# Transposing attention outputs by identity products on 64 rows, projecting with one full product per tile, and moving some waits and stores in an image tower

## The diff under test

The head outputs of a group were transposed by 4 transposes of 128x128, and projected by 16 products on 64 rows and 64 columns, each output tile summed over two halves. Now the transposes are 16 products with the identity on 64 rows, which write the two halves of the features below one another, and the projection is 4 products of 128x128, with the weight held as one 128x128 array. The products that turn the unit table into a row (t_row) go from t_route to t_l of the same round for the first block, with their reading by VectorE later in the round, and into another bank; t_route stands behind t_qv, and in the last round behind t_s. The output buffers of the chunks are three and have memory of their own; the store of a chunk is issued after the copy of a later chunk's rows. The last group's output is stored tile by tile. A memset on GpSimd at the start comes after the power step. Left out below: the list of semaphores, which gains y_st2.

```diff
@@ -45,6 +45,8 @@
             combine_after.append(max(at, combine_after[-1] + 1) if combine_after else at)
     SU = tuple({4: 5, 8: 10, 12: 14, 16: 20, 20: 24}[bt] for bt in BT)
     ROUTE_BANK = (0,) * (GROUPS - 3) + (1, 3, 5)
+    ROW_AT = tuple(7 if g < GROUPS - 4 else ROUTE_BANK[g] for g in LAST)
+    assert GROUPS - 4 not in LAST
     HP = 32
     VW = HD + 1
     VROW = 3 * 2 * VW + 64
...
@@ -120,7 +122,7 @@
         base = sb("base", [P, D])
         bias_b = sb("bias_b", [P, 2, D])
         wqv = sb("wqv", [P, 2 * D])
-        wp2 = sb("wp2", [P, 2, D])
+        wp = sb("wp", [P, D])
         selT = sb("selT", [P, E])
 
         hot = sb("hot", [P, 2, TILES, E], BF16)
...
@@ -156,8 +158,8 @@
         o = KR * GTOK
         hexT = arena_b[:, o:o + 2 * GTOK].rearrange("p (u t) -> p u t", u=2)
         o += 2 * GTOK
-        yb = arena_b[:, o:o + 2 * GTOK].rearrange("p (u t d) -> p u t d", u=2, t=GT)
         o += 2 * GTOK
+        yb = sb("yb", [P, 3, GT, D])
         assert o == 2 * 4 * GTOK
 
         def part(n):
...
@@ -248,8 +250,8 @@
                 patches(n)
             sp.dma_start(wqv[:, :], w_qv).then_inc(S["ld_attn"], 16)
             sp.dma_start(selT[:, :], sel_t).then_inc(S["ld_attn"], 16)
-            for b in range(2):
-                sp.dma_start(wp2[L * b:L * b + L, :, :], w_out).then_inc(S["ld_attn"], 16)
+            for k in range(2):
+                sp.dma_start(wp[L * k:L * k + L, :], w_out[:, k, :]).then_inc(S["ld_attn"], 16)
             sp.dma_start(keys_sb[:, :, :], keys).then_inc(S["ld_exp"], 16)
             sp.dma_start(values_sb[:, :, :], values).then_inc(S["ld_exp"], 16)
 
...
@@ -277,6 +279,12 @@
 
             def store_out(g):
 
+                if g == GROUPS - 1:
+                    for t in range(GT):
+                        sp.wait_ge(S["result_done"], GT * g + t + 1)
+                        sp.dma_start(out[g * GSEQ + 2 * t:g * GSEQ + 2 * t + 2].rearrange("b l d -> (b l) d"),
+                                     ob[:, g % OR, t]).then_inc(S[f"out_st{g % OR}"], 16)
+                    return
                 sp.wait_ge(S["result_done"], GT * (g + 1))
                 sp.dma_start(out[g * GSEQ:(g + 1) * GSEQ].rearrange("(t b) l d -> (b l) t d", b=2), ob[:, g % OR])\
                   .then_inc(S[f"out_st{g % OR}"], 16)
...
@@ -290,9 +298,9 @@
                 if combine_after[GT * g + GT - 1] + 4 >= CHUNKS:
                     store_out(g)
             for r in range(OR):
-                sp.wait_ge(S[f"out_st{r}"], 16 * GROUPS // OR)
-            sp.wait_ge(S["y_st0"], 16 * -(-CHUNKS // 2))
-            sp.wait_ge(S["y_st1"], 16 * (CHUNKS // 2))
+                sp.wait_ge(S[f"out_st{r}"], 16 * (GROUPS // OR + (GT - 1 if r == OR - 1 else 0)))
+            for u in range(3):
+                sp.wait_ge(S[f"y_st{u}"], 16 * ((CHUNKS + 2 - u) // 3))
 
         @block.gpsimd
         def _(pool):
...
@@ -310,10 +318,9 @@
             pool.iota(part_no[:, :], pattern=[[0, 1]], base=0, channel_multiplier=1,
                       allow_small_or_imprecise_dtypes=True).then_inc(S["c_pool"], 1)
 
-            pool.memset(a_tok[:, :, :, :, :].rearrange("p u t h x -> p (u t h x)"), 0.0).then_inc(S["tok_zero"], 1)
-
             pool.wait_ge(S["s_abs"], 1)
             pool.tensor_tensor(f_abs[:, :], f_abs[:, :], half[:, 0:6], ALU.pow).then_inc(S["s_powed"], 1)
+            pool.memset(a_tok[:, :, :, :, :].rearrange("p u t h x -> p (u t h x)"), 0.0).then_inc(S["tok_zero"], 1)
 
 
             def ln1_rstd(n):
...
@@ -376,8 +383,8 @@
                 if t in FIRST:
                     n = sum(SCH[:block_of(t) + 1])
                     pool.wait_ge(S["pos_y_done"], 2 * (block_of(t) + 1))
-                    pool.wait_ge(S["y_st0"], 16 * -(-n // 2))
-                    pool.wait_ge(S["y_st1"], 16 * (n // 2))
+                    for u in range(3):
+                        pool.wait_ge(S[f"y_st{u}"], 16 * ((n + 2 - u) // 3))
                 if t >= YR:
                     pool.wait_ge(S["result_done"], t - YR + 1)
                 gather(t, 0)
...
@@ -608,17 +615,17 @@
             def f_y(n):
 
                 act.wait_ge(S["y_in_psum"], n + 1)
-                if n >= 2:
-                    act.wait_ge(S[f"y_st{n % 2}"], 16 * (n // 2))
-                act.activation(yb[:, n % 2].rearrange("p t d -> p (t d)"), banks[Y_BANK][:, :], ACT.Copy)\
+                if n >= 3:
+                    act.wait_ge(S[f"y_st{n % 3}"], 16 * (n // 3))
+                act.activation(yb[:, n % 3].rearrange("p t d -> p (t d)"), banks[Y_BANK][:, :], ACT.Copy)\
                    .then_inc(S["y_copied"], 1)
 
             def store_chunk(n):
 
                 b, c = block_chunk(n)
                 act.wait_ge(S["y_copied"], n + 1)
-                act.dma_start(y_dram[b][c * GTOK:(c + 1) * GTOK, :].rearrange("(t p) d -> p t d", p=P), yb[:, n % 2])\
-                   .then_inc(S[f"y_st{n % 2}"], 16)
+                act.dma_start(y_dram[b][c * GTOK:(c + 1) * GTOK, :].rearrange("(t p) d -> p t d", p=P), yb[:, n % 3])\
+                   .then_inc(S[f"y_st{n % 3}"], 16)
             G = GROUPS - 1
             e_oT(G - 1)
             for r in range(4):
...
@@ -649,9 +656,9 @@
             for n in range(4, CHUNKS):
                 f_h(n)
                 f_y(n - 1)
-                store_chunk(n - 1)
                 if n + 2 < CHUNKS:
                     f_xT(n + 2)
+                store_chunk(n - 1)
             f_y(CHUNKS - 1)
             store_chunk(CHUNKS - 1)
 
...
@@ -914,8 +921,10 @@
 
             def d_etab(b):
 
-                bank = banks[ROUTE_BANK[LAST[b]] if LAST[b] != GROUPS - 4 else ROUTE_BANK[GROUPS - 3]]
+                bank = banks[ROW_AT[b]]
                 dve.wait_ge(S["tile_expert_ps"], b + 1)
+                if LAST[b] < GROUPS - 4:
+                    dve.wait_ge(S["sel_exp"], LAST[b] + 3)
                 dve.tensor_scalar(etab[0:1, b, 0], bank[0:1, 2 * P:3 * P], -1.0, None, ALU.add)\
                    .then_inc(S["tile_expert_done"], 1)
                 dve.tensor_copy(etab[0:1, b, 1], bank[0:1, 3 * P:4 * P]).then_inc(S["tile_expert_done"], 1)
...
@@ -925,8 +934,6 @@
                 ts = slice(GT * g, GT * g + GT)
                 bank = banks[ROUTE_BANK[g]]
                 dve.wait_ge(S["slots_ps"], g + 1)
-                if g - 1 in LAST and g <= GROUPS - 3:
-                    d_etab(LAST.index(g - 1))
                 if g in LAST:
                     dve.tensor_copy(count_f[:, :], bank[:, P:P + E]).then_inc(S["counts_read"], 1)
                 dve.tensor_tensor(prod[:, :, :, :], hot[:, :, ts, :],
...
@@ -1043,6 +1050,8 @@
                 if g == 0:
                     ln1_stats(GROUPS - 3)
                     ln1_stats(GROUPS - 2)
+                if g - 3 in LAST:
+                    d_etab(LAST.index(g - 3))
                 if old:
                     d_top(g - 1)
                 if g - 2 in LAST:
...
@@ -1244,21 +1253,23 @@
                     pe.wait_ge(S["probs_ready"], 4 * GROUPS)
                 elif g >= 1:
                     pe.wait_ge(S["sel_exp"], g)
-                for t in range(GT):
-                    mm = pe.transpose(banks[bank_of(g)][:, P * t:P * t + P],
-                                      o_sb[:, g % 2, t].rearrange("p b j d -> p (b j d)"), ident[:, :])
+                if g - 3 in LAST and g - 3 < GROUPS - 4:
+                    pe.wait_ge(S["tile_expert_done"], 2 * (LAST.index(g - 3) + 1))
+                for t in range(GT):
+                    for b in range(2):
+                        for k in range(2):
+                            r = slice(L * k, L * k + L)
+                            mm = pe.matmul(banks[bank_of(g)][r, P * t + L * b:P * t + L * b + L],
+                                           o_sb[r, g % 2, t, b].rearrange("p j d -> p (j d)"), ident[r, r],
+                                           start=True, stop=True)
                 mm.then_inc(S["oT_in_psum"], 1)
 
             def t_y(g):
 
                 pe.wait_ge(S["oT_copied"], g + 1)
                 for t in range(GT):
-                    for k in range(2):
-                        for b in range(2):
-                            r = slice(L * b, L * b + L)
-                            c = P * t + L * k
-                            mm = pe.matmul(banks[bank_of(g)][r, D * t:D * t + D], oT[r, 0, c:c + L], wp2[r, k, :],
-                                           start=(k == 0), stop=(k == 1))
+                    mm = pe.matmul(banks[bank_of(g)][:, D * t:D * t + D], oT[:, 0, P * t:P * t + P], wp[:, :],
+                                   start=True, stop=True)
                 mm.then_inc(S["proj_in_psum"], 1)
 
             def t_x2(g):
...
@@ -1271,6 +1282,8 @@
             def t_l(g):
 
                 pe.wait_ge(S["x2T_copied"], g + 1)
+                if g - 2 in LAST and g - 2 < GROUPS - 4:
+                    t_row(LAST.index(g - 2))
                 for t in range(GT):
```

(10 more changed lines are left out.)

## The program it belongs to

```python
h = tok(x)                                     # noisy linear, gate, W3, position code
n = layernorm(h)
q, v = split_heads(n @ W_qkv)                  # 8 heads of 16
a = softmax(100 * score(q, q) * scale)         # per head, 64 x 64
h = h + (merge_heads(a @ v) @ W_proj + b_proj)
n = layernorm(h).reshape(-1, 128)
val, idx = top_k(sigmoid(n @ expert_sel.T), 2)
w = zeros.at[token, idx].add(val)
out = einsum('teh,te,ehv->tv', relu(einsum('td,edh->teh', n, keys)), w, values)
return h + out
```

## The kernel as it stood

| | before |
|---|---|
| time, median of 3 runs | 305.13 us |
| time of the profiled execution | 305.4 us |
| its span | 303.7 us |
| PE / PE weight load busy | 223.7 / 189.7 us |
| DVE / ACT / POOL busy | 185.6 / 165.5 / 152.9 us |
| DMA moved | 41.49 MB |
| mean granted clock of PE | 0.906 |

### Profiler output for the unedited kernel

One profiled execution on the slowest core, in us unless ns is written; L12 is line 12 of the kernel. 1 busy time (PEld: TensorE's weight loads), 2 busy tenths in 40 slices (PEclk: granted clock), 3 DMA queues, 4 the chain that ended last, 5 costly groups with the idle time before them and its releaser, 6 DMA issues.

```text
span 303.7 us, 8656 instructions
## 1 busy us (share of the span) xinstructions
PE 223.7 (74%) x3004; PEld 189.7 (62%) x3004; DVE 185.6 (61%) x779; ACT 165.5 (54%) x355; POOL 152.9 (50%) x165
## 2 busy tenths in 40 slices
PE   1699997999999989996989899699989870000000
PEld 0245665888788779884879898699979870000000
DVE  3537988489888898887765868852255423222220
ACT  2177989788778667862716466666757550000000
POOL 5601521020257747572757077600477777777770
PEclk9999999999999999997979999999999996555555
DMA  6999960000011101110444468567899985333131
GB/s 164 349 393 399 310 189 0 4 3 2 2 35 44 52 22 54 31 55 21 146 137 130 139 191 254 166 166 203 226 247 270 269 223 130 86 87 86 52 86 43
DMA packets 56683, 41.49 MB, mean 137 GB/s; under 512 B 5568, under 2 KB 52288, under 8 KB 56384
## 3 DMA queue, kind: packets, MB, share of 16 engines
q1 hardware_dynamic: 35648, 24.15, 26.4%
q0 software_dynamic: 4096, 8.40, 10.1%
q10 hardware_dynamic: 16896, 8.39, 9.3%
HBM read 22.04 MB, written 18.87 MB: 135 GB/s over the span
## 4 chain that ended last, share of the span: by engine, by line
PE 46%; POOL 21%; DVE 15%; issue 9%; DMA 3%; ACT 3%; POOLq 0%; ACTq 0%; DVEq 0%
POOL arena_a L362 19%; PE bank L1115 9%; PE bank L1416 4%; PE bank L1260 4%; PE bank L1158 4%; PE bank L1220 4%; PE bank L1435 4%; PE bank L1234 3%; DMA y_rows<-arena_b 2%; PE bank L1404 2%; PE bank L1128 2%; PE bank L1194 2%; PE bank L1275 1%; PE bank L1182 1%; PE bank L1145 1%
## 5 line engine op out<-in xcount | busy, mean ns | idle before, releaser
L356 POOL DMA_INDIRECT xg_rows<-xn,pos_u x64 | 64.5, 1008 | 47.3 <-DVE pos_u L938 29.9
L362 POOL DMA_INDIRECT arena_a<-y_rows,pos_y x64 | 60.7, 949 | 38.7 <-DMA y_rows<-arena_b 19.5
L1058 DVE SCALAR_TENSOR_TENSOR h<-arena_a,topw,h 128x128 f32<-128x128 f32 x32 | 11.2, 351 | 43.3 <-DMA arena_a<-y_rows,pos_y 43.1
L1416 PE MATMUL bank<-arena_a,arena_b 128*128 128x128 f32 x256 | 34.4, 277 | 3.1 <-ACT arena_a L599 1.6
L1435 PE MATMUL bank<-values_sb,arena_b 128*128 x256 | 34.4, 277 | 2.9 <-ACT arena_b L613 2.8
L983 DVE COPY arena_b<-keys_sb 128x128 f32 x128 | 21.5, 241 | 24.5 <-PE bank L1416 18.8
L322 POOL TENSOR_TENSOR rstd<-veps,mhalf 128x4 f32<-128x4 f32 x8 | 8.3, 1036 | 50.7 <-DVE veps L754 50.7
L1416 PEld LDWEIGHTS bank<-arena_a,arena_b 128*128 128x128 f32 x256 | 31.1, 192 | 4.0 <-issue 2.1
L1435 PEld LDWEIGHTS bank<-values_sb,arena_b 128*128 128x128 f32 x256 | 31.1, 192 | 3.7 <-issue 3.7
L1115 PE MATMUL bank<-arena_a,wn_t 128*128 128x512 f32 x64 | 30.6, 629 | 2.3 <-DVE wn_t L692 2.3
L599 ACT ACTIVATE arena_a<-bank 128x512 f32<-128x512 f32 x32 | 19.1, 597 | 16.4 <-ACT arena_b L613 13.2
(11 more groups left out here) (158 smaller groups left out, 450.8 us busy)
## 6 DMA issues: line engine op xcount, KB each, us to landing
arena_a<-xg_rows SPq DMA_DIRECT2D x128, 64.0 KB
y_rows<-arena_b ACTq DMA_DIRECT2D x32, 256.0 KB
arena_a<-patches_t SPq DMA_DIRECT2D x8, 512.0 KB, 9.4
xg_rows<-zeros SPq DMA_DIRECT2D x16, 256.0 KB, 4.3
keys_sb<-keys_t SPq DMA_DIRECT2D x1, 2048.0 KB, 13.2
values_sb<-values_t SPq DMA_DIRECT2D x1, 2048.0 KB, 17.5
tokens_out<-arena_a SPq DMA_DIRECT2D x8, 256.0 KB, 2.6
xg_rows<-xn,pos_u POOLq DMA_INDIRECT x64, 2.2
```

The costliest lines, as they stand in the source:

```text
L356: pool.indirect_dma_start(xg_dram[b], bass.IndirectOffsetOnAxis(ap=pos_u[:, k, t:t + 1], axis=0), xn[:, t, :], None).then_inc(S[f"scat{b}" ...
L362: pool.indirect_dma_start(yg[:, t % YR, k, :], None, y_dram[block_of(t)], bass.IndirectOffsetOnAxis(ap=pos_y[:, k, t:t + 1], axis=0))\
L1416: mm = pe.matmul(banks[HID_BANK][:, P * t:P * t + P], keyc[:, n % KR, t], xgT[:, n % 2, P * t:P * t + P], start=True, stop=True)
```

## Forecast, written ahead of the run

The prediction took TensorE, busiest until chunk 15 lands, then 88 us of unchanged gathers to bound the kernel. Its terms came to 20 to 22 us; keeping three quarters, 16 us, it forecast 289 us, range 283 to 296 us.

## Measured

The kernel now needs 1.6% more time.

The changed kernel takes 309.59 us (median of 4 runs, 308.2 to 312.95); the kernel before took 304.75 us over its 4 runs by then. The ratio is 1.0163, 95% interval 1.0082 to 1.0244: slower by some 5 us, where 289 us was forecast. Single runs of one kernel differ by up to 2%, and the ratios leave the disturbed ones out.

The account below looks back on a forecast made before the run.

Parts of the forecast that it names:

- the wait is worth 5 us: Unit row no longer holding TensorE (3.1 us) and slot products leaving the idle point before a later projection: 5 us for both.
- the projection of 3.55 us: Projection on the chain of waits, behind a point where TensorE stood idle, which the slot products would leave.
- 1.6 us a group from the projection: Per group, 32 small products (2.18 us) become four full ones (0.54 us); some 11 to 13 us over eight groups.
- the transposes, taken to cost the same: Head-output transposes by 64 rows should cost what they cost now, two running side by side.
- every group's projection on the chain of waits: Until chunk 15 lands TensorE is busiest, 16.00 of 16 us in a middle stretch, each group's projection on that chain.
- the start: Earlier power step at the kernel's start, worth up to 1.75 us.
- the third buffer: Third output buffer frees chunk 15 of the experts from a store that took 4.67 us, worth 3 us.
- the stores: Split last store, worth some tenths of a us.
- 20 to 22 us: Sum of the forecast's terms in TensorE time, of which three quarters, 16 us, was kept.
- The end is set by the first gather: First gather of finished rows waits for chunk 15's store; 88 us of gathers follow, left as they are.
- VectorE does stop what TensorE saves: In attention groups VectorE, busy 13.57 of 16 us, holds TensorE; with the late unit table, no gain, ending at 302 us.
- The other fear: Unit table, written later, holds chunk 0 by some microseconds; with VectorE setting the pace, it would end at 302 us.

## Looking back

### Why the prediction was wrong

**The main cause.** The change is slower because it moves a wait of TensorE to a place behind which TensorE's clock stays at its lower level, 1.2 instead of 2.4 GHz, for some 27 us. TensorE's program has a round for each of the eight groups, 0 to 7. In round 6 TensorE waits about 3 us for VectorE in either kernel, and the granted clock falls to 0.50. In the kernel before the wait stood in the routing, in front of the q and v products; these took 3.30 us instead of 1.95 in the round before, and the clock was back about when they ended. In the changed kernel the unit row is taken later, the q and v products come ahead of the wait, and transposes, narrow products and one projection of 2 us come behind it; the clock is at 0.50 from about 140 to 167 us. With the order alone put back, the changed kernel took 301.5 us, 0.8% less than the kernel before; with the order alone, the kernel before took 313.57 us, 3.1% more. That the clock is the carrier, not the order as such, is shown by six useless products put into the gap: they kept the clock at 1.00 there and brought the changed kernel from 1.6% above to 0.7% below the kernel before. The mean clock of every run, most of them without a trace, says the same: TensorE's was 0.870 to 0.881 in the changed kernel's four runs, 0.901 to 0.913 with the order put back and 0.894 to 0.910 with the gap filled.

The Trainium skill, "TensorE: Matmul & The Clock Gate", Part 1, says that "the default state is throttled, and activity releases the throttle". The traces agree in that a gap is followed by 0.50 and that the same six products behind the gap brought 1.00 back within 5 us of its end. They do not show that being busy is enough: from 146 to 162 us TensorE of the changed kernel was busy 15.60 of 16 us, and the clock stayed at 0.50. Which property of the light work keeps the clock down was not separated here.

**The step that failed first: "the wait is worth 5 us".** The forecast took the 3.1 us before the unit row, and the idle time before a later projection, as time that the new order gives back. But the wait is for VectorE, which is busy with the routing (in the kernel before 13.14 of 16 us from 130 to 146 us); without the unit row TensorE ran on and stood still 2.84 us at the next thing it needed from VectorE. Of the 4.9 us that TensorE stood idle from 130 to 162 us, 3.2 us were left, and the work behind them ran at half clock. The chain of waits before held two signs of the clock: the projection of 3.55 us, where the others on the chain took 1.89 to 1.92, and the q and v products right behind the wait, which took 1.78 a round earlier (times on the chain are a little shorter than in the timeline):

```profile
140.25 3.14 PE bank L1158 x8
```

The first was read as a cost that would go away with the wait; neither was read as a warning about what stands behind a wait.

**The term that was mis-sized: 1.6 us a group from the projection.** The forecast divided busy time by the count of records, the entries that the trace lists. Every product in fp32 leaves two records here: four products of 128x128 are 8 records and 1.16 us, not 4 and 0.54. So a group's projection fell from 1.96 to 1.16 us at full clock. And the transposes, taken to cost the same, went from 0.60 to 1.15 us: the 4 transposes left 4 records, the 16 identity products, written as plain products, leave 32. The Trainium skill, "TensorEngine Tiling (Array Packing)", section Tile-to-Partition Mapping, says that column tiling disables the transpose mode for fp32, which would close the one-record form to transposes on 64 columns; no run here tried it. Net gain at full clock: 2.56 - 2.31 = 0.25 us a group, not 1.6. Nor was every group's projection on the chain of waits, as the forecast had it: six of eight were. With these products alone the kernel took 304.1 us, no difference (ratio 0.9988, interval 0.9954 to 1.0023).

**The terms for the start, the third buffer and the stores: up to 1.75, 3 and some tenths.** These and the new products together won 2.5 us (the changed kernel with the old order, 0.8% below the kernel before). None was run alone, but the two traces show their size: the token layer starts 1.2 us earlier (8.79 instead of 9.98 us); ScalarE's copy of chunk 15 waited 0.97 us for an earlier store before and waits for none now; and behind the first gather, where the split store is, the time is 88.1 us in both kernels. With the two terms above, the forecast added these up to 20 to 22 us; its own terms give about 21 to 23.

**What was right.** The end is set by the first gather and 88.1 us behind it, in both kernels. And VectorE does stop what TensorE saves, as the forecast feared; but it did not halve a gain, it moved a gap to a worse place. The other fear, that the later unit table holds the first chunk, is hidden in the changed kernel by the slow TensorE. Its first loads of chunk rows start 9.5 us later, before and after:

```profile
142.43 21.67 SPq L275 DMA_DIRECT2D arena_a<-xg_rows  x31
151.93 12.28 SPq L277 DMA_DIRECT2D arena_a<-xg_rows  x17
```

Yet TensorE waits only 0.41 us for the table and not at all for the rows. With the gap filled the fear comes true: 0.82 us for the table, 1.7 us for the rows of the first two chunks, and the clock at 0.50 once more for some 3 us.

### What to carry to other kernels

Before a wait is moved, look at what TensorE does behind the new place. In this kernel products of 128x256 brought the clock back within 2 to 4 us of their start in each trace that had them there; behind transposes and narrow products it stayed at half for 17 to 27 us, in three traces; a projection among them brought it back in one of these and not in the other two. If a wait can't be removed, put it in front of the densest work of the round, or fill it: both took the loss away here. And before products are costed from a list of records, count how many records one product leaves.

### What the runs showed of the hardware that was not expected

A gap of 2.84 us on TensorE cost far more than itself: the round behind it, from its first scores to the end of the first expert products, took 35.0 us (131.93 to 166.9), and 27.9 us (132.71 to 160.6) with the gap filled, though 2.9 us of that is the filling. Work that TensorE does for nothing can shorten a kernel.
